# A transformer layer on one core: attentions 0 and 1 interleaved, feed-forward stages moved

## The diff under test

The loops are written out. Attentions 0 and 1 run side by side, each with its own buffers and their tiles in turns. Feed-forward 0 runs in attention 2, feed-forward 1 in attention 3. Layer one of feed-forward 2 is placed in attention 3 as well, and its layer two (`hidden_by_chunk`) among layer one of feed-forward 3, followed by the remaining layers of both. Feed-forwards 0 and 1 use two banks where four were used. The two gate matmuls per sequence are replaced by 32 rows in the matmul of the latent queries, a tanh of those rows, and a DMA through memory that repeats each row eight times. The weights of the feed-forward are copied within HBM and loaded as they are; their low halves are summed where they were rounded and their remainder taken. The small weights come in three DMAs.

```diff
+
+LANE = (0, 1, 0, 0)
+BEFORE = (None, None, 0, 2)
+
+REGION = (0, 0, 0, 1)
+FTURN = (0, 1, 2, 0)
+
+
+ORDER = ([(0, k) for k in range(NT)] + [(1, k) for k in range(NT)]
+         + [(b, k + i) for k in range(NT, NSC, 2) for b in (0, 1) for i in range(2)]
+         + [(2, k) for k in range(NSC)] + [(3, k) for k in range(NSC)])
+LOCAL = [tile for tile in ORDER if tile[1] >= NT]
+BOTH = range(2 * NT, 2 * NSC)
...
+        misc = [(bank[6], bank[7]), (bank[4], bank[5]), (bank[6], bank[7]), (bank[6], bank[7])]
+        rem_bank = [bank[0], bank[3], bank[0], bank[0]]
+
+        fb = [(bank[4], bank[5])] * 2 + [bank[4:8], bank[0:4]]
...
+            def replicate_gates(b):
+
+                sp.wait_ge(tg_ready, b + 1)
+                if BEFORE[b] is not None:
+                    sp.wait_ge(o_ready, BEFORE[b] + 1)
+                    sp.wait_ge(gates_in, 32 * b)
+                sp.dma_start(gstage[NGATE * b:NGATE * b + NGATE, :], tg[LD:LD + NGATE, :]).then_inc(gates_out, 16)
+                sp.wait_ge(gates_out, 16 * b + 16)
+                for i, t in enumerate(("tl", "tr")):
+                    rows = NGATE * b + i * (D // HD)
+                    half = gstage[rows:rows + D // HD, :]
+                    sp.dma_start(of(b, t)[:, :], half.unsqueeze(1).to_broadcast([D // HD, HD, S])).then_inc(gates_in, 16)
...
+            pool.dma_start(wstage, wff).then_inc(stage_in, 16)
...
+            pool.wait_ge(stage_in, 16)
+            pool.dma_start(w[:, :].bitcast(F32).rearrange("p (i c) -> p i c", i=NCHECK), wstage.rearrange("(i p) c -> p i c", p=P)).then_inc(ff_in, 16)
...
-                w = slice(DH * i, DH * i + DH)
-                nc.gpsimd.tensor_tensor(wlo[:, w], wraw[:, w], whi[:, w].bitcast(F32), ALU.subtract).then_inc(w_lo, 1)
...
-            def split_weights(chunks):
-
-                for i in chunks:
-                    w = slice(DH * i, DH * i + DH)
-                    nc.scalar.activation(whi[:, w], wraw[:, w], ACT.Copy).then_inc(w_hi, 1)
...
+            def move_gq(b):
+                evacuate(b, "gq", of(b, "gqa")[0:LD, :], pbank(b, 3)[0:LD, :], gq_ready)
+                if b > 0:
+                    act.wait_ge(gates_out, 16 * b)
+                nc.scalar.activation(tg[LD:LD + NGATE, :], pbank(b, 3)[LD:LD + NGATE, :], ACT.Tanh, scale=0.5).then_inc(tg_ready, 1)
...
+            def sum_low_halves(i):
+
+                low_halves = w[:, NPART * i:NPART * (i + 1)].bitcast(mybir.dt.uint16)[:, 0::2]
+                if i > 0:
+                    act.wait_ge(low_sum, i)
+                nc.scalar.activation(lowjunk, low_halves, ACT.Copy, accum_out=lowsum[:, i:i + 1]).then_inc(low_sum, 1)
...
+                    spread_values(b + 1, range(P // W))
+                for j in range(KC):
+                    if not nxt:
+                        tanh(2, j, pair(j)[0])
+                    gelu(f, 1, j)
+                    if not nxt:
+                        high_part(2, 0, j)
+                if nxt:
+                    exp(at(b + 1, 0))
+                    exp(at(b + 1, 1))
...
+            for t in BOTH:
+                exp(t - 2)
+                i = t - BOTH[0]
+                if i == 5:
+                    act.wait_ge(ff_in, 16)
+                if i % 2 == 1 and 5 <= i < 15:
+                    sum_low_halves((i - 5) // 2)
+                if 3 <= i < 7:
+                    turned(0, i - 3)
+                if 9 <= i < 13:
+                    turned(1, i - 9)
+                if 0 <= i < 4:
+                    spread_values(0, [i])
+                if 12 <= i < 16:
+                    spread_values(1, [i - 12])
+            exp(BOTH[-1] - 1)
+            exp(BOTH[-1])
...
-                dve.wait_ge(w_lo, 2 * i + 2)
-                w = slice(DH * SPLIT[2 * i], DH * SPLIT[2 * i] + 2 * DH)
-                nc.vector.tensor_reduce(lowmax[:, i:i + 1], wlo[:, w].bitcast(F32), AX.X, ALU.max,
-                                        apply_absolute_value=True).then_inc(low_max, 1)
...
-                    split_x1(b)
+                if not nxt:
+                    dve.wait_ge(hl_ready[1][0], turn(1, KC))
+                    silu(2, 0, *pair(0))
+                residual(b)
+                if nxt:
+                    spread_queries(b + 1)
+                else:
+                    silu(2, 1, *pair(1))
+                normalise(b, 0, x1_ready)
+                if not nxt:
+                    silu(2, 2, *pair(2))
+                split_x1(b)
+                if not nxt:
+                    silu(2, 3, *pair(3))
                 if nxt:
...
+            for t in BOTH:
+                row_max(t)
+                if t >= BOTH[3]:
+                    transpose(t - 3)
+                if t == BOTH[-3]:
+                    remote_norm(0)
+            for t in BOTH[-3:]:
+                transpose(t)
+            largest_of_partitions()
+            gate_remote(0)
+            set_flag()
+            remote_norm(1)
+            combine(0)
+            pool_tokens(2)
+            gate_remote(1)
+            residual(0)
+            combine(1)
+            normalise(0, 0, x1_ready)
+            spread_latents(2)
+            residual(1)
+            split_x1(0)
+            spread_queries(2)
+            normalise(1, 0, x1_ready)
+            split_x1(1)
+            prepare_feed_forward()
+            for k in range(NT):
+                row_max(at(2, k))
...
                 terms = []
                 for kc, (xhi, xlo) in enumerate(chunks):
-                    w = slice(DH * (k0 + kc) + col, DH * (k0 + kc) + col + P)
-                    terms += [(whi[:, w], xhi), (whi[:, w], xlo)] + ([(wlo[:, w], xhi)] if low else [])
...
+            def early_layer(f, j, low):
+
+                if f == 2 and j < 2:
+                    pe.wait_ge(p_ready, len(ORDER))
+                    if j == 1:
+                        pe.wait_ge(rem_gated, 4)
+                elif f == 3 and j < 2:
+                    pe.wait_ge(h_ready[REGION[2]], turn(2, 2 + j) + 1)
+                first_layer(f, j, *pair(j), j - 2 if j >= 2 else None, low)
+
+            def hidden_by_chunk(f, m, low):
+
+                r = REGION[f]
+                pe.wait_ge(hl_ready[0][r], turn(f, m) + 1)
+                if m == 0:
+                    pe.wait_ge(y2_ready, 2)
+                    pe.wait_ge(xhl, 8)
+                for j in range(KC):
+                    cols = slice(DH * (2 + m) + P * j, DH * (2 + m) + P * j + P)
+                    for i, part in enumerate((hh(f, 0), hl(f, 0))):
+                        wm, xm = exact(w[:, cols], part[:, m, :], low)
+                        last = nc.tensor.matmul(fb[f][j][:, :], wm, xm, start=(m == 0 and i == 0), stop=(m == KC - 1 and i == 1))
+                    if m == KC - 1:
+                        last.then_inc(h1_full[r], 1)
...
-            def gate_products(b):
-                pe.wait_ge(gv_ready, b + 1)
-                nc.tensor.matmul(bank[0][:, :], gates[:, 0, :], q32[:, :], start=True, stop=True).then_inc(full["gl"], 1)
-                pe.wait_ge(vs_ready, b + 1)
-                nc.tensor.matmul(bank[1][:, :], gates[:, 1, :], q32[:, :], start=True, stop=True).then_inc(full["gr"], 1)
...
+                if not nxt:
+                    early_layer(2, 0, low)
+                hidden(f, 1, 0, low)
+                if not nxt:
+                    early_layer(2, 1, low)
+                hidden(f, 1, 1, low)
+                hidden(f, 1, 2, low)
+                if not nxt:
+                    early_layer(2, 2, low)
...
+                if not nxt:
+                    early_layer(2, 3, low)
...
+            for t in BOTH:
+                i = t - BOTH[0]
+                if i % 2 == 0:
+                    scores_of_two(t)
+                if i >= 2:
+                    shift(t - 2)
+                if 2 <= i < 6:
+                    transpose_latent(0, i - 2)
+                if i == 7:
+                    latent_values(0)
+                if 8 <= i < 12:
+                    transpose_latent(1, i - 8)
+            pe.wait_ge(r_in, 16 * 5)
+            shift(BOTH[-2])
+            latent_values(1)
+            shift(BOTH[-1])
+            pe.wait_ge(low_max, 1)
...
             def others(low):
 
-                with pe.Fori(1, B - 1) as b:
-                    scores_phase(b, True, low)
-                    mix_phase(b, True, True, low)
-                scores_phase(B - 1, True, low)
-                mix_phase(B - 1, False, True, low)
+                scores_phase(2, 0, low)
+                mix_phase(2, True, 0, low)
+                scores_phase(3, 1, low)
+                mix_phase(3, False, 1, low)
 
                 for j in range(KC):
-                    first_layer(B - 1, j, last_pair[j][0], last_pair[j][1], None, low)
-                hidden_last(0, fbank, low)
-                hidden_last(1, last_bank, low)
-                last_layer(B - 1, fbank[0])
+                    early_layer(3, j, low)
+                    hidden_by_chunk(2, j, low)
```

(215 more changed lines are left out.)

904 lines of the change are left out of this document (409 added, 495 removed).

## The computation

```python
# attention, per sequence: 16 heads of 8 over windows of 32, and 8 heads over 64 pooled latents
Q, K, V = x @ wq, x @ wk, x @ wv
local = softmax(mask(Qb @ Kw.T / sqrt(8))) @ Vw            # own and previous block of 32
rem = (softmax(mask(GQ @ GK.T / sqrt(8))) @ GV) @ r_out_w  # latents
gl, gr = sigmoid(Q . gate_local_w), sigmoid(Q . gate_remote_w)   # one gate per head
x = layernorm(x + (gl * local + gr * rem) @ w_out)
# feed-forward, weights ternary times 8, 128 -> 512 -> 512 -> 512 -> 128
h = silu((x @ w1.T) * s1) * ((x @ w2.T) * s2)
h = gelu((h @ h1.T) * sh1)
h = gelu((h @ h2.T) * sh2)
x = layernorm(x + (h @ w3.T) * s3)
```

## Baseline

| what | value |
|---|---|
| time, median of 3 runs | 293.1 us (289.9 to 293.91) |
| time of the profiled execution | 292.98 us |
| its span in the trace | 291.1 us |
| TensorE matmuls, busy | 227.4 us (78%) |
| VectorE, busy | 168.6 us (58%) |
| ScalarE, busy | 132.3 us (45%) |
| GpSimd, busy | 93.7 us (32%) |
| TensorE's share of the chain of waits | 52% |
| VectorE's share of it | 19% |
| issue's share of it | 9% |

### Its profile

How to read it: one execution, slowest core, us unless ns; L and a number is a source line. 1 busy time by engine, 2 the same in 40 slices (tenths; PEclk the granted TensorE clock), 3 DMA queues, 4 the chain that set the end, 5 groups by cost and what they waited for, 6 DMA issues and landing times.

```text
span 291.1 us, 7947 instructions
## 1 busy us (share of the span) xinstructions
PE 227.4 (78%) x3418; PEld 155.2 (53%) x3433; DVE 168.6 (58%) x307; ACT 132.3 (45%) x252; POOL 93.7 (32%) x109
## 2 busy tenths in 40 slices
PE   2973766574658889999769889999878879869870
PEld 0342541152346645677647644777664467757660
DVE  1531537997403788763434798553768894275404
ACT  2223766017304764478124671685376451162530
POOL 5535863002001254350132470720534553003101
PEclk9996866599755899999966999999999999988997
DMA  5592000002000000010020000010010000000101
GB/s 151 145 365 63 2 2 1 2 2 73 2 5 2 2 6 0 2 36 2 6 74 5 2 2 2 0 38 0 5 39 2 2 2 0 0 2 0 36 0 36
DMA packets 7412, 8.14 MB, mean 28 GB/s; under 512 B 1072, under 2 KB 5760, under 8 KB 7376
## 3 DMA queue, kind: packets, MB, share of 16 engines
q1 hardware_dynamic: 6528, 4.64, 5.5%
q0 software_dynamic: 848, 2.96, 3.0%
HBM read 6.54 MB, written 1.05 MB: 26 GB/s over the span
## 4 chain that ended last, share of the span: by engine, by line
PE 52%; DVE 19%; ACT 9%; issue 9%; DMA 4%; POOL 2%; SPq 2%; POOLq 0%; ACTq 0%; DVEq 0%
PE bank L709 14%; PE bank L690 9%; PE bank L751 5%; PE bank L741 5%; DVE rrec L541 5%; PE bank L699 3%; DMA s3b<-s 3%; PE bank L674 3%; PE bank L767 2%; PE bank L684 2%; DVE rrec L555 2%; ACT ploc L313 2%; DMA gka<-const 2%; ACT th L347 2%; ACT wraw L385 2%
## 5 line engine op out<-in xcount | busy, mean ns | idle before, releaser
L255 POOL TENSOR_TENSOR hl<-wraw,hh 128x512 fp32r<-128x512 f32 x24 | 31.6, 1325 | 80.1 <-ACT hh L351 80.1
L503 DVE TENSOR_REDUCE nmax<-bank 128x8 fp32r<-128x512 f32 (+3 forms) x48 | 29.5, 621 | 43.3 <-PE bank L690 35.7
L709 PE MATMUL bank<-hh,whi 128*128 128x512 f32 x96 | 40.6, 423 | 2.1 <-POOL hl L255 2.1
L709 PE MATMUL bank<-hl,whi 128*128 128x512 f32 x96 | 37.7, 393 | 0.0
L385 ACT ACTIVATE wraw<-bank,scol 128x512 f32<-128x512 f32 x32 | 21.2, 686 | 25.2 <-PE bank L709 17.3
L239 POOL TENSOR_TENSOR veps<-var,eps 128x4 f32<-128x4 f32 x8 | 2.1, 268 | 89.7 <-DVE var L491 89.7
L690 PEld LDWEIGHTS bank<-k,qx 32*32 32x32 f32 x2048 | 23.9, 116 | 12.0 <-issue 12.0
L313 ACT ACTIVATE ploc<-bank 128x512 f32<-128x512 f32 x32 | 19.1, 598 | 23.6 <-PE bank L699 21.6
L690 PE MATMUL bank<-k,qx 32*32 32x64 f32 x2048 | 27.3, 252 | 2.6 <-issue 2.6
L351 ACT ACTIVATE hh<-wraw 128x512 fp32r<-128x512 f32 x32 | 19.9, 630 | 11.5 <-DVE wraw L520 6.2
L262 POOL TENSOR_TENSOR hs<-pT 128x256 f32<-128x256 f32 x32 | 22.8, 736 | 7.1 <-DVE pT L510 7.1
(11 more groups left out here) (120 smaller groups left out, 419.4 us busy)
## 6 DMA issues: line engine op xcount, KB each, us to landing
xTs<-xT SPq DMA_DIRECT2D x4, 256.0 KB, 3.1
xs<-x SPq DMA_DIRECT2D x4, 256.0 KB, 2.9
wraw<-h1T POOLq DMA_DIRECT2D x1, 1024.0 KB, 6.2
wraw<-h2T POOLq DMA_DIRECT2D x1, 1024.0 KB, 8.6
out<-yo SPq DMA_DIRECT2D x4, 256.0 KB, 2.6
pT<-const SPq DMA_DIRECT2D x1, 512.0 KB, 3.9
cst<-const SPq DMA_DIRECT2D x1, 302.0 KB, 3.0
wraw<-w1T POOLq DMA_DIRECT2D x1, 256.0 KB, 8.4
```

What stands on the lines that cost most here:

```text
L255: nc.gpsimd.tensor_tensor(hl[n][:, j, :], h32[n][:, j, :], hh[n][:, j, :].bitcast(F32), ALU.subtract).then_inc(hl_ready[n], 1)
L503: nc.vector.tensor_reduce(nmax[:, k, :], ps[:, 0:UB * n].rearrange("p (u n) -> p u n", n=n), AX.X, ALU.max, negate=True).then_inc(max_read ...
L709: last = nc.tensor.matmul(ps[:, :], wt, xt, start=(m == 0), stop=(m == len(terms) - 1))
```

## Expected

TensorE was to bound the kernel once a feed-forward runs, VectorE a lone attention's mix. The terms -60 + 22 - 2 + 3 + 12 made -25 us, near 268; the clock might return 2: 266 us, range 256 to 280.

## Measured

Run time went up by 1.9%.

The changed kernel took 297.63 us as the median of four runs (296.77 to 299.77), and the kernel before 293.02 us (289.9 to 293.91). The ratio is 1.019, with a 95% interval of 1.009 to 1.028. The change made the kernel slower by about 2%, where the prediction had it 9% faster. Ratios leave out the executions that ran over 1.5% above the fastest of their kernel, at a lower granted clock.

What follows compares the result with a forecast made beforehand.

Steps and rivals of the forecast that it cites:

- the sum's 266.2: Whole kernel: the prediction's stages added up to 266.2 us, before the 2 us it took off for the clock.
- What bounds the kernel: TensorE from 82.5 us on, busy 55.8 of 60.0 us; VectorE, busy 24.3 us, in attention 0's 28.0 us mix.
- The start, 1 us longer: Start to the first local tile: the longer prologue costs about 1 us, 21 us where 20.0 stood.
- The pair's scores, 39 us for 30: Scores of attentions 0 and 1 together: about twice TensorE's 19.5 us, 39 us where 30 stood.
- The pair's mix, 40 us for 28: Mix of both attentions: about twice VectorE's 24.3 us, less four passes of 1.13 us; 40 us where 28 stood.
- Attention 2, 2 us less: Step with attention 2: it loses the gate products and the loop's jumps, -2 us.
- Attention 3, 3 us more: Attention 3 takes up a layer one, half the 6.3 us of a hidden layer: +3 us.
- the end, 12 us more: Feed-forward 2's layers two, three and last add 6.3 + 6.3 + 3.9 us, some 5 in holes: +12.
- The clock, 2 us back: Denser work may raise the start's granted clock of 0.72 and give back some 2 us.

## Afterwards

### Why the prediction was wrong

The forecast was 266 us, faster by 9%. Measured were 297.6 us against 293.0, slower by 1.9%.

**The main cause.** The changed program makes engines wait in three places for work that stands in the wrong order. The copy of the weights within HBM is issued ahead of the small transfers of the start. The output projection of attention 0 stands behind latent queries that wait for attention 1. And sixteen small copies on ScalarE stand ahead of the Gelus that two banks wait for. With the three moved and nothing else changed the kernel took 287.6 us, 0.987 of the kernel before, where the changed kernel is at 1.019 of it. So these waits are what turned a gain of 1.3% into a loss of 1.9%: 3.1 points or 9 us. The largest is the copy: issued later, and nothing else changed, it gave 1.5 points or 4.4 us, with the first local tile at 28.2 us instead of 36.5.

They explain 9 of the 31.6 us that the forecast missed. The rest were terms of the sum that came out larger. The profiled execution of the kernel with the three moves spans 282.2 us, 16.0 us over the sum's 266.2, and 15.4 of these are in the start (7.4) and in the pair's scores (8.0).

Point by point:

- **What bounds the kernel.** The prediction said that TensorE bounds it once a feed-forward runs, and VectorE the mix of a lone attention. The first stands: TensorE is busy for 56.8 of the 63.8 us of attention 2. The second stands only in part: VectorE is busy for 32.2 of the 44.6 us of the pair's mix, 72%, where it was 24.3 of 28.0 with one attention, 87%.
- **The start, 1 us longer.** This is the step that failed most: it became 16.6 us longer, 36.6 us instead of 20. The prediction put the longer prologue at 1 us and took its transfers as free. The copy of 2.5 MB, issued at 1.4 us, held the constants until 15.0 us. With the copy issued late they landed at 7.3 us. With the three moves the start was still 8.4 us longer than before, 7.4 more than forecast. Of these, 2.9 us lie before the first key product (10.2 us for 7.3), among them a wait of 2 us at VectorE. The other 5.5 us come behind it, where two sets of projections and eight latent tiles stand before the first local tile: TensorE is busy for 18.9 us of the start, for 13.2 us before.
- **The pair's scores, 39 us for 30.** They took 43.8 us, with TensorE busy for 37.2 us. The busy time was a little under twice the 19.5 us of one attention; the prediction let the engine's gaps go to zero, and 6.6 us of them stayed, 3.7 of which ended with an exponential of ScalarE. With the three moves it was 47.0 us with 36.3 busy, the gaps now including a stall of 3.6 us beside the load of the weights. Why the other gaps stay was not tried.
- **The pair's mix, 40 us for 28.** It took 44.6 us, and 40.4 us once the output projection stood first. That the second number meets the 40 is luck. The 40 were to be VectorE's work, and VectorE was busy for only 32.2 us (31.6 with the projection first): the work for the next attention stands in this stage once and not twice, and one softmax division had gone into the scores. The other 12.4 us (8.8) were waits, which the prediction had at nothing.
- **Attention 2, 2 us less.** It took 4.1 us more, 63.8 us for 59.7. The prediction did not price that the hidden layers lose two of their four banks, and so wait when ScalarE has other work ahead of a Gelu. With the small copies behind the Gelus and nothing else changed, the step took 59.7 us, as before the change, and 58.4 us with all three moves, so the loss was all of this kind: a wait of 1.8 us, and 2.1 us more of TensorE's busy time at a lower clock behind it.
- **Attention 3, 3 us more, and the end, 12 us more.** They were 4.8 and 13.7 us. Both came out 1.7 to 1.8 us larger, so they held roughly. What the early layer gains was not asked: with layer one of feed-forward 2 put back behind attention 3 the kernel took 299.6 us, at the same ratio of 1.019.
- **The clock, 2 us back.** The granted clock was 0.77 in the pair's scores and 0.71 in its mix, against 0.72 and 0.82 for one attention. It rose in the scores, whose busy time was 37.2 us and not 39, and fell in the mix. Over the pair as a whole it was 0.74, against 0.77 over the one attention (means of these figures, weighted by length), so no 2 us were given back.

**Why the gain is small even without the waits.** Up to attention 2 the kernel with three moves stands at 119.9 us against 144.3, so the pair is worth 24.4 us in the profiled executions. Of what follows, attention 2 gains 1.3 us, attention 3 loses 3.1 and the end loses 13.8, together 15.6 us. The spans leave 8.9 us of gain and the medians 3.7 us (1.3%), as this profile is of the fastest execution. A feed-forward beside an attention had been nearly free: attention 0 alone took 58 us in the kernel before, with a wait of 5 us for the weights in it, and a step with a feed-forward about 60. Merging two attentions takes away one such place, and work of the feed-forwards that stood beside attentions is paid for in attention 3 and at the end. That reading is drawn from the stages and was not tried by itself.

### What to carry to other kernels

A large transfer that nothing needs soon belongs behind the small ones that the first instructions wait for: a copy of 2.5 MB at the head cost 8.3 us of start and 4.4 us of the time. When two chains are interleaved, look through each engine's program for an instruction that waits for the one chain and stands ahead of what the other chain needs; the busy sum of the slowest engine is only the least that a stage can take while these stand. And a stage that is merged away also takes with it the gaps in which other work was hidden, so price what was hidden there at its full cost elsewhere.

### What the runs showed of the hardware

A transfer of 182 KB to SBUF took 12.4 us with a copy of 2.5 MB within HBM beside it and 4.7 us without, though they were issued by different engines. The Trainium skill, page "DMA: Bandwidth & Descriptors", section "Queues, rings and completion order", says that each DMA engine takes turns between the queues it has work for, a packet at a time. The trace agrees, and shows what it means when packets differ in size. This is what the DMA engines began from 4 to 10 us in the changed kernel (packets, MB, share of 16 engines), the copy being in q0 and the small transfers in q1:

```profile
q0 software_dynamic: 57, 2.33, 102.5%
q1 hardware_dynamic: 45, 0.04, 3.8%
```

The packets are not far from one for one, but one of the copy has 41 KB and took 1.7 us at the median, and one of the small transfers has about 1 KB. So the small ones came nearly to a stand. The first packet of the constants began at 11.2 us, when the copy was all but done, and at 3.8 us in the kernel with the copy late.

TensorE stood for 3.5 and 3.6 us in the middle of a row of score matmuls, with nothing of the program to wait for, while the DMA engines, with the load of 2.5 MB among their work, moved 304 GB/s. With the load held back the same place cost 0.6 us, and a stall of 3.0 us appeared further on, where the load had gone. What it lacked were its instructions: each time it went on 1.4 to 1.6 us after a packet of 16 KB of the DMA queue for instructions had ended. That packet took 1.0 to 1.1 us with the load and without, but it began 3.5 us after the first score matmul beside the load and 0.4 to 1.0 us after it without. The Trainium skill, page "Runtime: NRT & Kernel Launch", section "Instruction fetch mechanics", says that a sequencer fetches its program block by block over a DMA queue of its own, with a cost that is mostly hidden. The trace agrees on the blocks, and beside the load the cost was not hidden, as the 3.5 and 3.6 us show.

At the start VectorE's second gate selection, on 16 columns, took 2.27 us where the first took 0.27 us. It ended at 17.55 us, when a memset of GpSimd that ran from 15.71 us for 1.80 us had ended. The Trainium skill, page "SBUF — State Buffer", section "SBUF: two separate sides", says that VectorE, in some of its modes, and GpSimd lock a shared pair of ports for a whole instruction. The trace agrees with such a lock, and it stood on the chain of the start, for about 2 us. With the copy late the constants landed 7.7 us earlier, the memset again ran beside the selection, and the selection again took 2.27 us. It was not tried with the memset elsewhere.

```profile
15.09 2.45 DVE L728 TENSOR_SCALAR gsel<-cst,ws 128x16 f32<-128x16 f32 x2 [15.09 <-DMA cst<-const]
...
15.71 1.80 POOL L302 MEMSET plat<- 128x2048 f32 x1
```
